# Adding the causal mask of self-attention in the score banks with VectorE instead of TensorE, with re-ordered engine queues

## The diff under test

TensorE no longer multiplies `identb` by `mask2`; its score matmuls each start and stop by themselves. VectorE has a new step, `sa_mask`, that adds the mask to the 128 x 128 diagonal blocks of all eight heads in one instruction, in place in `quad`; `sa_max` waits for it. The queues of all engines are in a new order, with the same steps otherwise. The release of `quad` stays with the last exponentials.

```diff
             @element
+            def sa_mask(i, u):
+
+                nm, s, w = score_tiles(u)
+                if i == 0:
+                    dve.wait_ge(ld_cst, 16 * LD_CST)
+                dve.wait_ge(*sa.after("pe", f"su{u}", i))
+                diagonal = quad[:, :, 0:KC * w].rearrange("p r (c m) -> p r c m", c=KC)[:, :, :, w - P:w]
+                nc.vector.tensor_tensor(diagonal, diagonal, mask2[:, 0:P].unsqueeze(1).unsqueeze(1).to_broadcast([P, 4, KC, P]),
+                                        op=ALU.add).then_inc(sa.sem["dve"], 1)
+
+            @element
             def sa_max(i, u):
                 nm, s, w = score_tiles(u)
-                dve.wait_ge(*sa.after("pe", f"su{u}", i))
+                dve.wait_ge(*sa.after("dve", f"mk{u}", i))
                 for r in range(4):
                     dve.wait_ge(*sa.after("act", f"ex{u}{r}1", i - 1))
...
                 for c in range(KC):
                     for r in range(4):
                         rows = slice(r * L, (r + 1) * L)
-                        mm(dst[r][:, c * w:(c + 1) * w], q[rows, c, qs], k4[r][rows, 0:w], start=c == 0, stop=False)
-                for r in range(4):
-                    if u == "A":
-                        last = mm(dst[r][:, 0:KC * P], identb[:, :], mask2[:, :], start=False, stop=True)
-                    else:
-                        last = mm(dst[r].rearrange("p (c k t) -> p c k t", c=KC, k=2)[:, :, 1, :], identb[:, :],
-                                  mask2[:, :].rearrange("p (c t) -> p c t", c=KC), start=False, stop=True)
+                        last = mm(dst[r][:, c * w:(c + 1) * w], q[rows, c, qs], k4[r][rows, 0:w], start=True, stop=True)
                 last.then_inc(sa.sem["pe"], 1)
...
 # the start of VectorE's queue; all queues are re-ordered in this way from end to end
             sp_ln(1)
+            pro_v(5)
+            sa_mask(0, "A")
             sa_max(0, "A")
+            pro_v(0)
             sp_ln(2)
-            pro_v(7)
+            sa_inv(0, "A")
+            pro_v(6)
+            sa_mask(0, "B")
             sa_max(0, "B")
-            sa_inv(0, "A")
-            pro_v(3)
-            pro_v(2)
+            pro_abs()
+            sp_ln(3)
+            sa_mask(1, "A")
+            sa_max(1, "A")
             sa_inv(0, "B")
-            sa_max(1, "A")
```

More of the change, by code:

```diff
@@ L37 @@
[L37 to L41, removed]
@@ L680, in _ @@
             pro_t1()
-            xp_rstd(2)
             sp_rstd(5)
-            xp_norm(2)
             sp_norm(5)
             sp_rstd(6)
+            xp_rstd(2)
+            xp_norm(2)
+            f1_quant(0, 1)
+            f1_b2(0)
+            f1_quant(0, 0)
+            f1_scale(0, 0)
             xp_b2(1)
-            f1_quant(0, 1)
+            f1_scale(0, 1)
             xp_b2(2)
-            f1_quant(0, 0)
-            f1_scale(0, 1)
-            f1_scale(0, 0)
+            sp_norm(6)
@@ L733, in _ @@
+            f2_scale(1, 1)
             f1_scale(3, 1)
+            f2_quant(2, 1)
+            f1_quant(3, 0)
+            f2_scale(2, 1)
+            xp_b2(5)
             f1_scale(3, 0)
             xp_rstd(6)
+            xp_norm(6)
+            f1_quant(4, 1)
+            f1_b2(2)
+            f1_scale(4, 1)
             f2_scale(2, 0)
-            xp_norm(6)
-            f2_quant(2, 1)
-            f2_rms(3, 0)
+            f1_b2(3)
             f1_quant(4, 0)
             f1_b2(4)
-            f2_quant(3, 0)
@@ L1009, in _ @@
-            sa_copy(1, "A", 0)
-            xp_xT(0)
-            sp_xT(3)
-            sa_exp(2, "A", 0)
-            sa_exp(2, "A", 3)
+            sp_k(2)
+            sa_copy(0, "B", 1)
+            sa_copy(0, "B", 3)
+            sa_copy(0, "B", 2)
+            sa_exp(1, "A", 3)
+            sa_exp(1, "A", 2)
+            sa_exp(1, "A", 1)
+            sa_exp(1, "A", 0)
+            so_rd(0)
+            pro_wvo()
+            sp_xT(3)
+            f2_pre(1)
+            sa_exp(1, "B", 3)
@@ L1014, in _ @@
+            sa_exp(1, "B", 1)
+            sa_exp(1, "B", 0)
+            sa_exp(1, "B", 2)
+            sp_q(3)
+            sp_v(1)
+            pro_k(0)
+            sa_copy(1, "A", 0)
+            sa_copy(1, "B", 0)
+            sa_copy(1, "B", 2)
+            xp_xT(0)
+            sa_copy(1, "A", 1)
             sa_exp(2, "A", 1)
             sa_exp(2, "A", 2)
+            sa_exp(2, "A", 3)
             xp_q(0)
+            sa_exp(2, "A", 0)
+            sa_copy(1, "B", 3)
+            sa_copy(1, "B", 1)
@@ L1017, in _ @@
+            sp_v(2)
+            sp_k(3)
+            sp_xT(4)
             so_rd(1)
-            sp_q(3)
-            sa_copy(1, "B", 2)
-            sp_k(3)
+            xs_exp(0, 0, 2)
+            xs_exp(0, 0, 0)
             sa_copy(2, "A", 1)
-            xs_exp(0, 0, 0)
-            sa_copy(2, "A", 0)
+            xs_exp(0, 1, 0)
+            sp_k(4)
             xs_exp(0, 0, 3)
             xs_exp(0, 0, 1)
-            xs_exp(0, 0, 2)
+            xs_exp(0, 1, 1)
             xs_exp(0, 1, 3)
@@ L1054, in _ @@
-            xs_exp(1, 0, 1)
-            xs_exp(1, 0, 2)
-            xs_exp(1, 1, 2)
-            xp_xT(2)
+            xs_exp(1, 0, 3)
+            sa_copy(3, "A", 1)
+            sp_xT(5)
+            xs_exp(1, 0, 0)
+            xs_exp(1, 1, 0)
             xs_exp(1, 1, 3)
             xs_exp(1, 1, 1)
-            xs_exp(1, 1, 0)
-            sa_exp(3, "B", 3)
+            xs_exp(1, 1, 2)
+            xs_exp(1, 0, 2)
+            xm_relu(0, 0)
+            sa_exp(3, "B", 1)
+            xp_xT(2)
@@ L1077, in _ @@
-            sa_copy(3, "B", 3)
-            sp_xT(5)
-            xs_exp(2, 1, 0)
-            xs_exp(2, 0, 0)
-            xs_exp(2, 1, 3)
-            f1_qT(0, 1)
-            xs_exp(2, 0, 1)
-            xs_exp(2, 0, 2)
+            sa_copy(3, "A", 0)
+            f1_qT(0, 1)
+            xs_exp(2, 0, 2)
+            xs_exp(2, 0, 1)
+            so_rd(3)
+            sa_copy(3, "B", 2)
+            sa_copy(3, "B", 3)
+            sp_v(4)
+            sp_k(5)
+            f1_qT(0, 0)
+            xs_exp(2, 1, 1)
@@ L1121, in _ @@
+            sp_v(5)
+            sa_exp(5, "A", 1)
+            so_rd(4)
+            sa_exp(5, "A", 0)
+            sa_exp(5, "A", 2)
+            f2_ssq(0, 0)
+            sp_xT(6)
+            sa_copy(5, "A", 1)
+            xm_relu(2, 1)
+            xp_xT(3)
             f1_qT(1, 0)
             sa_exp(5, "B", 1)
+            sa_exp(5, "B", 3)
+            sa_exp(5, "B", 0)
+            xp_q(3)
             sa_exp(5, "B", 2)
-            sa_exp(5, "B", 0)
-            sa_copy(5, "B", 1)
-            xm_relu(2, 1)
@@ new lines, in _ @@
+            xp_xT(4)
+            sa_copy(5, "B", 1)
+            f1_pre(2)
+            f2_ssq(1, 1)
+            sp_q(6)
+            xs_exp(3, 0, 1)
+            xp_q(4)
+            xs_exp(3, 0, 2)
+            sa_copy(5, "A", 0)
+            xs_exp(3, 0, 0)
+            xs_exp(3, 1, 3)
+            f1_qT(2, 0)
+            xs_exp(3, 0, 3)
+            sa_copy(5, "B", 2)
+            f1_qT(2, 1)
+            xs_exp(3, 1, 0)
+            xs_exp(3, 1, 1)
+            xs_exp(3, 1, 2)
+            f2_pre(4)
@@ L1172, in _ @@
+            xs_exp(4, 0, 0)
+            sa_exp(6, "A", 0)
+            sa_exp(6, "A", 2)
+            xm_relu(3, 0)
+            xs_exp(4, 0, 3)
+            xm_relu(3, 1)
+            xs_exp(4, 0, 2)
+            xs_exp(4, 1, 2)
+            xs_exp(4, 0, 1)
+            f2_hT(1, 1)
             xs_exp(4, 1, 3)
-            sa_copy(6, "A", 1)
             sa_exp(6, "B", 3)
             xp_xT(5)
-            xs_exp(4, 1, 1)
+            sa_exp(6, "B", 0)
             sa_exp(6, "B", 1)
-            xs_exp(4, 0, 0)
@@ L1205, in _ @@
-            sa_exp(7, "A", 2)
-            xs_exp(5, 1, 0)
-            sa_exp(7, "A", 1)
-            xs_exp(5, 1, 1)
+            sa_exp(7, "A", 1)
+            sa_exp(7, "A", 2)
+            xm_relu(4, 0)
+            f1_qT(3, 0)
+            f1_qT(3, 1)
+            sp_v(7)
+            xs_exp(5, 1, 3)
+            xs_exp(5, 0, 3)
+            f2_hT(2, 1)
+            sa_copy(7, "A", 0)
+            sa_exp(7, "B", 2)
+            xp_xT(6)
+            sa_exp(7, "B", 0)
+            sa_exp(7, "B", 3)
@@ L1209, in _ @@
+            sa_exp(7, "B", 1)
+            xs_exp(5, 0, 1)
+            xp_q(6)
+            xs_exp(5, 1, 2)
+            f1_gelu(3, 0)
+            sa_copy(7, "B", 3)
+            sa_copy(7, "B", 1)
+            f1_pre(3)
+            so_rd(7)
             sa_copy(7, "A", 1)
-            xs_exp(5, 1, 2)
-            xs_exp(5, 1, 3)
+            f1_gelu(3, 1)
+            sa_copy(7, "B", 0)
+            sa_copy(7, "B", 2)
             f2_hT(2, 0)
-            xs_exp(5, 0, 0)
-            f2_pre(6)
@@ L1257, in _ @@
-            xs_exp(7, 0, 2)
-            xs_exp(7, 0, 0)
-            f1_qT(5, 0)
-            xs_exp(6, 1, 0)
-            f1_gelu(4, 1)
-            f1_qT(5, 1)
-            f2_ssq(4, 1)
+            f1_qT(5, 0)
```

(450 more changed lines are left out.)

1183 lines of the change are left out of this document (461 added, 722 removed).

## The computation

```python
# self-attention: 8 heads of 128, 2 groups of keys and values with latents of 32
q = (x @ wq).reshape(Bq, Tq, N_KV, N_REP, HEAD_DIM)
k_lat = (x @ wk_down).reshape(Bq, Tq, N_KV, D_LAT)
v_lat = (x @ wv_down).reshape(Bq, Tq, N_KV, D_LAT)
k = jnp.einsum('bkhl,ld->bkhd', k_lat, wk_up)
v = jnp.einsum('bkhl,ld->bkhd', v_lat, wv_up)
scores = jnp.einsum('bqhrd,bkhd->bhrqk', q, k) * scale
causal = jnp.tril(jnp.ones((Tq, Tq), dtype=bool))
scores = jnp.where(causal, scores, jnp.finfo(scores.dtype).min)
probs = jax.nn.softmax(scores, axis=-1)
y = jnp.einsum('bhrqk,bkhd->bqhrd', probs, v)
...
# the layer
x = x + attention(layernorm(x))
x = x + cross_attention(layernorm(x), ctx_768)      # 16 heads of 16, then relu MLP 256 -> 512 -> 256
x = x + feed_forward(x)                             # rmsnorm, int8 rounding, 256 -> 1024 -> 256, gelu
```

## Baseline

| | before |
|---|---|
| median of 3 runs | 316.72 us (315.85 to 317.3) |
| the profiled execution: its time / its span | 316.17 us / 314.4 us |
| TensorE matmul (PE) busy | 296.1 us, 94%, 2974 instructions |
| TensorE weight load (PEld) busy | 242.5 us, 77% |
| ScalarE (ACT) busy | 236.7 us, 75%, 627 instructions |
| VectorE (DVE) busy | 235.0 us, 75%, 439 instructions |
| GpSimd (POOL) busy | 160.6 us, 51% |
| chain of work that ended last | PE 79%, POOL 6%, DVE 4%, issue 3%, ACT 3%, DMA 2% |
| mean granted TensorE clock | 0.978 of full speed |

### Its profile

The page is one execution under the profiler, slowest core; times in us unless marked ns, Lnnn a source line. Parts: engine busy times, 40 slices in busy tenths (PEclk is TensorE's granted clock), DMA queues, the critical chain, the costliest instruction groups (busy, mean ns, idle before and its releaser), DMA issues.

```text
span 314.4 us, 8738 instructions
## 1 busy us (share of the span) xinstructions
PE 296.1 (94%) x2974; PEld 242.5 (77%) x2974; DVE 235.0 (75%) x439; ACT 236.7 (75%) x627; POOL 160.6 (51%) x315
## 2 busy tenths in 40 slices
PE   5699999999999999999999999999999999989555
PEld 5377678788888988888888888988887888877343
DVE  1134695598569977768899977967887998998963
ACT  1269968559548679998887799867985688898752
POOL 3382325832464720745577243664253856567783
PEclk9599999999999999999999999999999999999968
DMA  7999000000000000000000000000000000000012
GB/s 200 364 372 324 4 1 2 3 0 2 2 1 4 2 0 2 3 2 1 2 2 3 1 19 18 2 3 19 19 3 6 14 18 19 20 0 20 16 35 69
DMA packets 11955, 12.54 MB, mean 40 GB/s; under 512 B 1668, under 2 KB 11144, under 8 KB 11912
## 3 DMA queue, kind: packets, MB, share of 16 engines
q1 hardware_dynamic: 10648, 11.40, 10.8%
q10 hardware_dynamic: 1264, 0.59, 0.7%
HBM read 9.89 MB, written 2.10 MB: 38 GB/s over the span
## 4 chain that ended last, share of the span: by engine, by line
PE 79%; POOL 6%; DVE 4%; issue 3%; ACT 3%; DMA 2%; SPq 1%; DVEq 0%; POOLq 0%; ACTq 0%
PE bank L1964 8%; PE bank L1987 8%; PE bank L1811 8%; PE bank L1996 8%; PE bank L1892 7%; PE bank L1817 4%; PE quad L1871 4%; PE bank L1978 4%; PE bank L1904 4%; PE bank L2016 4%; PE quad L1954 4%; PE bank L2035 3%; DMA xres<-in_x 2%; PE bank L1844 2%; PE bank L1805 2%
## 5 line engine op out<-in xcount | busy, mean ns | idle before, releaser
L876 ACT ACTIVATE c_p<-bank 77x512 f32<-77x512 f32 x64 | 35.7, 594 | 10.7 <-PE bank L1964 10.4
L1964 PE MATMUL bank<-ident,c_s 128*77 128x128 f32 x256 | 34.7, 274 | 0.1
L846 ACT ACTIVATE a_p<-bank 128x512 f32<-128x512 f32 x48 | 27.7, 610 | 6.9 <-PE bank L1892 4.7
L1987 PE MATMUL bank<-c_y,xw_s 128*128 128x128 f32 x256 | 31.5, 277 | 0.1
L1987 PEld LDWEIGHTS bank<-c_y,xw_s 128*128 128x128 f32 x256 | 30.1, 192 | 1.2 <-ACT f_hT L928 0.5
L1964 PEld LDWEIGHTS bank<-ident,c_s 128*77 128x77 f32 x256 | 29.3, 148 | 1.9 <-issue 0.8
L1996 PE MATMUL bank<-xw_s,c_h 128*128 128x256 f32 x128 | 30.4, 382 | 0.0
L837 ACT ACTIVATE a_sB<-quad,a_nmB 128x256 f32<-128x256 f32 x64 | 29.4, 482 | 0.6 <-DVE a_nmB L1328 0.5
L1377 DVE TENSOR_REDUCE c_nm<-quad 128x16 f32<-128x1232 f32 x16 | 22.9, 1433 | 4.2 <-PE quad L1954 4.1
L1328 DVE TENSOR_REDUCE a_nmB<-quad 128x8 f32<-128x2048 f32 x8 | 18.3, 2285 | 9.7 <-PE quad L1876 9.7
L1996 PEld LDWEIGHTS bank<-xw_s,c_h 128*128 128x128 f32 x128 | 23.2, 190 | 2.8 <-issue 0.2
(11 more groups left out here) (140 smaller groups left out, 776.1 us busy)
## 6 DMA issues: line engine op xcount, KB each, us to landing
out<-f_o SPq DMA_DIRECT2D x16, 128.0 KB, 1.7
xres<-in_x SPq DMA_DIRECT2D x1, 1536.0 KB, 9.5
c_p<-in_wqT SPq DMA_DIRECT2D x2, 512.0 KB, 6.6
c_p<-in_wo SPq DMA_DIRECT2D x1, 1024.0 KB, 8.7
f_h<-in_fw1T SPq DMA_DIRECT2D x1, 1024.0 KB, 11.6
c_s<-in_fw2T SPq DMA_DIRECT2D x1, 1024.0 KB, 11.1
xw_s<-in_xw SPq DMA_DIRECT2D x2, 512.0 KB, 9.8
fb_s<-in_fb SPq DMA_DIRECT2D x1, 512.0 KB, 6.6
```

Of the source, the lines that this page charges most:

```text
L846: nc.scalar.activation(dst, src, ACT.Copy).then_inc(sa.sem["act"], 1)
L876: nc.scalar.activation(c_p[0:M, :, qt * P:(qt + 1) * P].rearrange("p (c j g) t -> p c j g t", c=KC, g=Q2)[:, :, j, :, :], bank("xs", f"tr{ ...
L1964: last = nc.tensor.transpose(dst[0:M, g * P:(g + 1) * P], c_s[:, qt, j, g, :], ident[:, :])
L1987: last = mm(bank("xm", f"w1{t}", i)[:, m * P:(m + 1) * P], xw1_s[:, c, m * P:(m + 1) * P], c_y[:, t, c, :], start=c == 0, stop=c == KC - 1)
```

## Expected

The prediction took TensorE to bound the kernel: 316.7 us, less 7.8 us for departing mask matmuls, plus 2 us for the start, the end and failed cover, gives 310.9 us, in a range from 307 to 316 us.

## Timing with the edit

The kernel now needs 1.1% less time.

| | before | after |
|---|---|---|
| median | 316.69 us (315.85 to 317.3, 4 runs) | 313.1 us (312.49 to 313.53, 4 runs) |
| ratio, 95% interval | | 0.9893 (0.9868 to 0.9918) |
| profiled execution: time / span | 316.17 / 314.4 us | 312.69 / 310.9 us |
| TensorE busy | 296.1 us | 290.4 us |
| TensorE idle in the span | 18.3 us | 20.5 us |

The kernel became 3.6 us (1.1%) faster. The forecast was 310.9 us, so 2.2 us of the expected gain of 5.8 us did not come.

What follows compares the result with a forecast made beforehand.

Steps and rivals of the forecast that it cites:

- TensorE bounds the kernel, and work that leaves its queue shortens the time: TensorE, mid-span: busy 40.00 of 40 us; a departing instruction saves its start-to-next-start distance unless a new wait replaces it.
- Nearly all of 7.8 us is on the path: Mask matmuls leaving TensorE: eight part A groups at 0.45 us plus eight part B at 0.53 us save 7.8 us.
- An addition takes 1.23 us, 19.7 us in all: VectorE: 16 mask additions over 1024 elements per partition, estimated from 417 ns for 256 elements and 689 ns for 512.
- The longer way through the banks can be covered by the new order: Scores to bank release: each addition lengthens the path about 0.75 us; reordered queues can place other TensorE work there.
- 2 us lost at the start, the end and where cover fails: Charge of 2 us for the start, the end and places where TensorE's other work cannot cover the longer path.
- The strongest way to end slower: Tightly refilled banks make TensorE wait out every addition: 11.9 us more, 328.6 us; slower by over 0.5% had chance 0.08.

## Review

### Why the prediction was right in its direction and range, and 2.2 us too low

The measured gain of 3.6 us (by the interval 2.6 to 4.2) has three terms, each measured by taking one part of the change out: the mask matmuls off TensorE give 5.2 us, the new order of the queues takes 1.8 us back, and the additions on VectorE take 0.3 to 0.5 us, which is not clear of nothing. The terms come to 2.9 to 3.1 us; the kernel before took 316.04 us beside these runs and 316.69 us beside the kernel after, and that difference makes up the rest. **The main cause of the gain is the matmul work that left TensorE, and the main reason that it is not larger is that this work was worth 5.2 us and not the forecast 7.8 us.** With no mask anywhere the kernel took 310.81 us in the old order against 316.04 us with the mask on TensorE; in the new order it took 312.64 us without mask, 317.75 us with the mask on TensorE and 313.1 us with it on VectorE.

**"TensorE bounds the kernel, and work that leaves its queue shortens the time": right.** Both orders show it, by 5.2 and 5.1 us.

**"Nearly all of 7.8 us is on the path": this step failed, by size.** The sum took 0.45 us from the start of a part A's mask matmuls to the next work and 0.53 us for a part B, eight times each. Both were read rightly, but the distance is 0.44 or 0.45 us at 14 of the 16 places, and all 16 add up to 7.3 us. The kernel does not get them all. With the two traces of the old order laid side by side, step by step, the kernel without mask gains 0.36 to 0.54 us at most groups (its lead over before grows from 3.57 to 4.01 us across one of them, and from 4.95 to 5.49 us across another), but at one early group it gains nothing in the end and at some it keeps only 0.1 to 0.3 us. Two things are visible there. TensorE comes earlier to a step that is not ready: the waits that its timeline lists between 20 and 265 us rise from 0.7 to 1.4 us. And some of the steps behind take longer than before; four transposes that follow the scores of part A are passed in 0.49 us (32.61 to 33.10) where they took 0.44 us (34.29 to 34.73) behind the mask's matmuls. From the first score matmul to the last of the cross-attention MLP, 5.4 us of 7.3 arrive. A "busy 40.00 of 40 us" was taken to mean that there is no slack, but a mask matmul shows 275 ns although four of them take only 0.61 us, so the next one starts after 115 ns or so, and a wait shorter than that overhang does not show as idle time. The Trainium skill warns of the same measure: "Perfetto Trace Analysis", section "Identifying the Most-Contended Engine", holds that the matmul busy share is not a good measure of how close TensorE is to its limit, because its instructions are pipelined, and tells the reader to use the share of peak arithmetic and the busy share of weight loads. The trace agrees: in the stretch where TensorE was busy for 40.00 of 40 us before, its weight loads were busy for 33.40 us. How the missing 1.9 us divide between the two things, and why the transposes take longer, was not isolated and stays open. Making the mask's matmuls twice in the old order cost 5.2 to 8.0 us by the runs, which does not separate 5.2 from 7.3.

**"An addition takes 1.23 us, 19.7 us in all": right.** It took 1226 ns, 19.6 us in all. The Trainium skill, "VectorE: DVE Perf Modes", section "The TRN2 errata — SBUF-src ops pay a fixed extra latency per instruction", gives (N + 151) / 0.96 ns for a float32 addition, tested there at 512 and 2048 elements; the estimate by it is 1224 ns for 1024 elements, and the trace agrees.

**"The longer way through the banks can be covered by the new order": right, and more than forecast.** The additions cost 9.7 us in the old order, where each was put just ahead of its maximum (320.53 us with them against 310.81 us without any mask), and 0.3 to 0.5 us in the new one (313.1 against 312.64 us). The reason seen in the traces: in the new order ScalarE still has other copies to do when the maximum is ready. In one part A the maximum came 1.62 us later and the exponentials started at 38.20 us in place of 38.19 us. Over all 16 parts the room between the maximum and the first exponential was 1.26 us in the mean without additions, against 0.67 us in the old order. The room in the new order is about one addition of 1.23 us wide. With two additions for each part, the kernel took 326.18 us.

**"2 us lost at the start, the end and where cover fails": right in size, wrong in cause.** I charged this to the additions, and that the losses came to 2.1 to 2.3 us is luck. The additions are nearly innocent; it is the new order that loses 1.8 us whatever does the mask (312.64 against 310.81 us without any, 317.75 against 316.04 us with the matmuls), a term that the prediction put at nothing. It loses them early, between 20 and 160 us, where TensorE is idle for 4.5 us against 1.2 us without any mask. The largest of these waits is 1.35 us long: TensorE comes to the scores of a part B 0.9 us sooner behind those of part A than in the old order, and the exponentials empty the banks 0.5 us later. So the copies ahead of the exponentials, which give the additions their room, are also part of the order's price. In all, the order bought cover for 9.7 us of additions at a price of 1.8 us.

**The strongest way to end slower, TensorE waiting out every addition, 328.6 us:** it did not happen in the changed kernel. It half happened in the old order, at 9.7 of 19.6 us: there the kernel with the additions in place of the matmuls was indeed slower than before, 320.5 us.

In sum: 5.2 in place of 7.8 us accounts for 2.6 us, and the losses were 2.1 to 2.3 us in place of 2.0. That is 2.7 to 2.9 us for a miss of 2.2 us; the difference is again that between the two medians of the kernel before.

### What to carry to other kernels

What it costs to move work off the engine that bounds a kernel depends on the room in the rest of the chain, so move and order have to be judged together: here the same move made the kernel 1.3% slower in the old order and 1.1% faster in the new one. Take off an order's own price by running it with the moved work left out. And do not count on all of the start-to-start distances in a queue that looks full: here three quarters of them (5.4 of 7.3 us in the traces) came through.

### What was not expected of the hardware

Cost against added work had a knee. With the new order, the first addition in each score part cost 0.3 to 0.5 us in all, a second of the same length 13.1 us. Part of that second cost is TensorE's clock. In the table by windows of the kernel with two additions, TensorE had been idle for 1.3 of 4, 0.6 of 4 and 2.0 of 4 us before the granted clock fell to 0.50, that is 1.2 GHz:

```profile
32.00:36.00 4.00, 2.71 (x24) 1.83 (x27) 4.00 (x2) 4.00 (x18) 0.00 (x0) 1.00 0.00 0
36.00:40.00 4.00, 3.38 (x46) 2.23 (x38) 3.93 (x8) 3.60 (x8) 2.66 (x4) 1.00 0.00 0
40.00:44.00 4.00, 2.03 (x24) 1.23 (x28) 1.40 (x5) 3.25 (x18) 0.67 (x1) 0.78 0.02 4
44.00:48.00 4.00, 4.00 (x36) 2.22 (x33) 2.92 (x6) 1.31 (x4) 0.00 (x0) 0.50 0.01 2
```

The 16 score matmuls of a part B took 2.09 us there and 1.15 us at full clock. The four executions of this kernel line up with their mean granted clock: 324.06 us at 0.984, 325.44 at 0.974, 326.92 at 0.969 and 327.23 at 0.963. So about 2 us of the 13.1 (the median of 326.18 less 324.06 us) go with the clock, and about 11 us remain at the clock of 0.984 that the kernel after had too. Only one of the four executions had that clock, so this share is an estimate. That TensorE's clock has these two levels and falls to the lower one behind idle time is stated in the Trainium skill, "TensorE: Matmul & The Clock Gate", section "What's actually happening"; this trace agrees, with 1.00 and 0.50; the 0.78 is the mean of a stretch in which it fell.
